# Cross-attention and quantized FFN: x2 centred by a centred context, squares on ScalarE, tokens turned in bf16 inside layer 1

### What does this kernel compute?

```
def _align_one(small, large):          # context, layernorm(x)
    D = _pairwise_euclidean(small, large)
    R = _dtw_cost(D)
    i_idx, j_idx, valid = _backtrack(R, T_small, T_large)
    contrib = small[i_idx] * valid[:, None]
    return zeros((T_large, d)).at[j_idx].add(contrib)

x = x + _xattn(ctx_1024, _layernorm(x))                    # called x2 below
x = x + _ffn(_layernorm(x), w1, b1, w2, b2)
# _ffn: h = relu(quant_linear(x, w1, b1)); quant_linear(h, w2, b2)
# quant_linear: s = max(x) / 255 over ALL of x; q = clip(round(x / s), 0, 255)
```

### What does the change do?

The context rows are made to have mean zero by ACT in the first stage (sum, then subtraction), and the negative mean of each token of x is put into an extra row of the path, row 77, against a row of ones in the context, so that the product gives x2 with mean zero at once. The variance is then the mean of squares, which ACT takes, and DVE takes no statistics of x2. A row of the path is now one interval: columns are clamped between two limits (POOL) and compared with themselves (DVE). The means are computed by one more product for each batch, kept, and added back in layer 2 by ACT (`whole`) before POOL may use a tile of x2. Normalizing, turning and copying leave the x2 stage: the rows of x2 are scaled and rounded in place (POOL and DVE; the first batch by ACT and DVE) and turned as bf16 between the matmuls of layer 1, one batch ahead. PE turns the last weights after the pieces of the path and not before them. The step is spread over partitions by one product where there were two. POOL waits for the first bias before it scales tokens. The core of the diff:

```diff
+        H = [big[:, (n + 2) % 4 * NF * S:((n + 2) % 4 + 1) * NF * S].rearrange("p (f s) -> p f s", f=NF) for n in range(4)]
...
+            sp.wait_ge(x_means_ready, 1)
+            sp.dma_start(mean_dram, mean_rows[:, :]).then_inc(x_means_out, 16)
+            sp.wait_ge(x_means_out, 16)
+            sp.wait_ge(ways_on, 1)
+            sp.dma_start(R[T:T + 1, 0:6 * S], mean_dram[0:6 * Q].rearrange("n (o p) -> o (n p)", o=1)).then_inc(mean_rows_in, 16)
+            sp.dma_start(COST[T:T + 1, S:3 * S], mean_dram[6 * Q:NT].rearrange("n (o p) -> o (n p)", o=1)).then_inc(mean_rows_in, 16)
...
-
-                    pool.wait_ge(path_ready, b)
...
-                    pool.wait_ge(differences_held, b - 1)
-                    pool.wait_ge(gathered, Q * (b - 1))
-                g.tensor_tensor(path[b % 2], spans[0], spans[1], ALU.mult).then_inc(path_ready, 1)
...
+            pool.wait_ge(row_scales_ready, 1)
+            pool.wait_ge(bias1_ready, 1)
+            pool.wait_ge(x2_spilled, 16 * B)
+            for b in range(1, B):
+                for q in range(Q):
+                    ins = g.tensor_scalar(X[:, b, q, :], X[:, b, q, :], norm[:, 3, b * Q + q:b * Q + q + 1], MAGIC, ALU.mult,
+                                          ALU.add)
+                ins.then_inc(tokens_scaled, 1)
...
-                pool.wait_ge(x2_back[odd], (pair + 1) * 16)
                 for q in range(Q):
+                    pool.wait_ge(x2_whole, pair * (2 * Q) + (odd * Q + q + 1))
...
+                if b >= 2:
+                    act.wait_ge(context_summed, b - 1)
+                a.activation(ybuf[0:T, 1 + b % 2, :], ctx_rows[0:T, b, :], ID, accum_out=csum[0:T, 0, b:b + 1]).then_inc(context_summed, 1)
+            act.wait_ge(context_summed, B)
...
+            a.activation(cmean[0:T, 0:B * B:B + 1], csum[0:T, 0, :], ID, scale=1.0 / D).then_inc(context_means, 1)
+            act.wait_ge(context_means, 2)
+            for b in range(B):
+                a.activation(ctx_rows[0:T, b, :], ctx_rows[0:T, b, :], ID, bias=csum[0:T, 1, b:b + 1]).then_inc(context_centred, 1)
...
-                for q in range(Q):
-                    a.activation(ybuf[:, q, :], X[:, b, q, :], ID, bias=small[:, b % 2, 6, q:q + 1],
-                                 scale=small[:, b % 2, 5, q:q + 1]).then_inc(y2_ready, 1)
-                    if q == 1 and b + 1 < B:
-                        root(b + 1, B + b + 2)
-                for k in range(K):
-                    act.wait_ge(y2_turned, b * K + k + 1)
-                    a.activation(Y2T[:, b, k, :], bank[k][:, :], ID).then_inc(y2_copied, 1)
-
...
+            def square(n):
+                act.wait_ge(x2_ready, n + 1)
+                if n >= 2:
+                    act.wait_ge(squared, n - 1)
+                a.activation(bank[1 + n % 2][:, :], X[:, n // Q, n % Q, :], ACT.Square, accum_out=norm[:, 1, n:n + 1]).then_inc(squared, 1)
...
+            for n in range(26):
+                square(n)
+            root2(B + 1, 0, 24)
+            for n in range(26, NT):
+                square(n)
+            act.wait_ge(means_done, 1)
+            a.activation(mean_b, bank[0][0:B, :], ID).then_inc(means_out, 1)
+            root2(B + 2, 24, NT)
+            act.wait_ge(row_scales_ready, 1)
+            for q in range(2):
+                a.activation(Z0[:, q, :], X[:, 0, q, :], ID, bias=magic[:, :], scale=norm[:, 3, q:q + 1]).then_inc(first_scaled, 1)
+            act.wait_ge(tokens_turned, 1)
+            a.activation(XQ[:, 0, :, 256:512], bank[7][:, :].bitcast(BF16).rearrange("p (k s) -> p k s", k=K),
...
             act.wait_ge(x2_spilled, 16 * B)
             for n in range(B):
-                if n == 2:
-                    act.wait_ge(tokens_rounded, B)
...
+            def whole(i):
+                act.wait_ge(x2_back[i % 2], 16 * (i // 2 + 1))
+                for q in range(Q):
+                    a.activation(XB[:, i % 2, q, :], XB[:, i % 2, q, :], ID, bias=mean2[:, q, order[i]:order[i] + 1]).then_inc(x2_whole, 1)
...
                                      bias=magic[:, :], scale=qsc[:, 1, 1:2]).then_inc(hidden_scaled, 1)
+                if i >= 1:
+                    whole(i - 1)
+            whole(B - 1)
...
+            dve.wait_ge(columns_ready, 64)
+            link(v.scalar_tensor_tensor(out=span[0:T, :, :], in0=ps[:, 1, :].unsqueeze(1).broadcast_to([T, 2, P]), scalar=0.0,
+                                        in1=bases[0:T, :, :], op0=ALU.is_gt, op1=ALU.mult))
+            v.scalar_tensor_tensor(out=span[0:T, 0, :], in0=ps[:, 0, :], scalar=-1.0, in1=span[0:T, 0, :], op0=ALU.mult,
+                                   op1=ALU.add).then_inc(vector_step, 1)
...
+            link(v.tensor_reduce(limits[0:T, :, :], span[0:T, :, :].rearrange("p n (c b) -> p n b c", b=B), AX, ALU.max))
+            v.tensor_scalar(limits[0:T, 1, :], limits[0:T, 1, :], -1.0, FAR + CW + 1, ALU.mult, ALU.add).then_inc(limits_ready, 1)
+            dve.wait_ge(limits_ready, 1)
+            link(v.tensor_scalar(path[0][0:T, :], columns[0:T, :], limits[0:T, 0, 0:1], limits[0:T, 1, 0:1], ALU.min, ALU.max))
...
             def on_path(b):
-
-                c3, sp3 = codes_and_ends(b)
-                if b >= 1:
-                    dve.wait_ge(path_ready, b)
-                for n, op in ((0, ALU.is_ge), (1, ALU.is_le)):
-                    ins = v.tensor_tensor(spans[n].rearrange("p (c j) -> p c j", c=C), c3, sp3[n], op)
-                ins.then_inc(compared, 1)
+                if b:
+                    dve.wait_ge(clamped, b)
+                v.tensor_tensor(path[b][0:T, :], path[b][0:T, :], columns[0:T, :], ALU.is_equal).then_inc(path_ready, 1)
...
-                    n = b * Q + q
-                    if b < B:
-                        dve.wait_ge(gathered, n + 1)
-                        v.tensor_tensor_reduce(X[:, b, q, :], bank[4 + n % 4][:, :], X[:, b, q, :], 1.0, -3.0e38,
-                                               ALU.add, ALU.max, rmax[:, b % 2, q:q + 1]).then_inc(x2_ready, 1)
-                    if p >= 0:
...
-                    dve.wait_ge(differences_ready, 2 * b + 2)
-                    v.tensor_scalar(both_spans, both_spans, 1.0, 0.0, ALU.min, ALU.max).then_inc(differences_held, 1)
+            for n in range(NT):
+                b, q = n // Q, n % Q
+                dve.wait_ge(gathered, n + 1)
+                v.tensor_tensor_reduce(X[:, b, q, :], bank[4 + n % 4][:, :], X[:, b, q, :], 1.0, -3.0e38,
...
+                                       ALU.add, ALU.max, norm[:, 0, n:n + 1]).then_inc(x2_ready, 1)
+                if q == 1 and b + 2 < B:
+                    on_path(b + 2)
+                if n >= 24 and n < 31:
+                    norm_step(n - 24, 0, 24)
...
 
                 v.tensor_reduce(ymax[:, NT + n:NT + n + 1], src, AX, ALU.max).then_inc(max_ready, 1)
-                dve.wait_ge(max_turned, n + 1)
-                link(v.tensor_reduce(qrow[:, 0:1], bank[7][0:1, 0:P], AX, ALU.max))
-                link(v.tensor_scalar(qrow[:, 1:2], qrow[:, 0:1], EPS_Q, 1.0 / 255.0, ALU.max, ALU.mult))
-                v.reciprocal(qrow[:, 2:3], qrow[:, 1:2]).then_inc(step_ready, 1)
                 dve.wait_ge(step_spread, n + 1)
-                v.tensor_copy(qsc[:, n, :], bank[6][:, 0:2]).then_inc(step_copied, 1)
-                dve.wait_ge(step_copied, n + 1)
+                link(v.tensor_reduce(qsc[:, n, 0:1], bank[7][:, 0:P], AX, ALU.max))
+                link(v.tensor_scalar(qsc[:, n, 0:1], qsc[:, n, 0:1], EPS_Q, 1.0 / 255.0, ALU.max, ALU.mult))
+                v.reciprocal(qsc[:, n, 1:2], qsc[:, n, 0:1]).then_inc(step_known, 1)
+                dve.wait_ge(step_known, n + 1)
...
+            v.tensor_scalar(norm[:, 3, :], norm[:, 4, :], qsc[:, 0, 1:2], None, ALU.mult).then_inc(row_scales_ready, 1)
+            dve.wait_ge(row_scales_ready, 1)
+            for q in (2, 3):
+                link(v.tensor_scalar(Z0[:, q, :], X[:, 0, q, :], norm[:, 3, q:q + 1], MAGIC, ALU.mult, ALU.add))
+            dve.wait_ge(weights_turned, 2 * NF)
+            v.tensor_scalar(wqb[:, 2:4, :], Z0[:, 2:4, :], MAGIC, 0.0, ALU.subtract, ALU.max).then_inc(tokens_rounded, 1)
+            dve.wait_ge(first_scaled, 2)
+            v.tensor_scalar(wqb[:, 0:2, :], Z0[:, 0:2, :], MAGIC, 0.0, ALU.subtract, ALU.max).then_inc(tokens_rounded, 1)
             link(v.tensor_scalar(aff[:, 0, :], wsc[:, 1, 0:NF], qsc[:, 0, 0:1], None, ALU.mult))
+            dve.wait_ge(tokens_turned, 2)
+            v.tensor_copy(XQ[:, 0, :, 0:256], bank[6][:, :].bitcast(BF16).rearrange("p (k s) -> p k s",
+                                                                                  k=K)).then_inc(tokens_copied, 1)
             dve.wait_ge(biases_in, 32)
             on_grid(aff[:, 1, :], bcol[:, 0:NF], aff[:, 0, :], [aff[:, 2 + i, :] for i in range(4)], bias1_ready)
...
+            def tokens_down(b):
+                dve.wait_ge(tokens_scaled, b)
```

(250 more changed lines are left out.)

124 lines of the change are left out of this document (37 added, 87 removed).

### Where does the old version spend its time?

The page is one execution under the profiler, slowest core; times in us unless marked ns, Lnnn a source line. Parts: engine busy times, 40 slices in busy tenths (PEclk is TensorE's granted clock), DMA queues, the critical chain, the costliest instruction groups (busy, mean ns, idle before and its releaser), DMA issues.

```text
span 538.1 us, 6231 instructions
## 1 busy us (share of the span) xinstructions
PE 386.4 (72%) x1754; PEld 193.1 (36%) x1775; DVE 413.2 (77%) x1394; ACT 307.5 (57%) x400; POOL 163.1 (30%) x133
## 2 busy tenths in 40 slices
PE   2988881320013444899876999999998999999765
PEld 2645440110011212446444444444443444444322
DVE  5899884999999985599997269966676767777052
ACT  2655546960003445127787999899897993415050
POOL 2044360000000000243407200000000199999947
PEclk9998986555555555559986999999999999999978
DMA  8997944034000000033340578720002379898924
GB/s 277 334 318 130 185 64 68 2 141 172 1 0 1 1 1 1 1 156 158 157 176 1 234 286 339 302 88 0 0 1 79 110 315 379 310 381 320 358 109 156
DMA packets 33680, 82.18 MB, mean 153 GB/s; under 512 B 15366, under 2 KB 15622, under 8 KB 26742
## 3 DMA queue, kind: packets, MB, share of 16 engines
q1 hardware_dynamic: 33126, 81.90, 43.8%
q10 hardware_dynamic: 528, 0.00, 0.0%
HBM read 45.46 MB, written 36.43 MB: 152 GB/s over the span
## 4 chain that ended last, share of the span: by engine, by line
DVE 30%; PE 29%; DMA 12%; issue 10%; POOL 8%; SPq 5%; ACT 4%; ACTq 0%; POOLq 0%; DVEq 0%
PE bank L1126 21%; POOL w1q_store L451 6%; DMA cost_dram<-big 4%; PE bank L1086 4%; DVE big L834 4%; DVE big L760 4%; DVE big L768 2%; DMA big<-in_x 2%; DVE big L877 2%; SPq L293 2%; POOL w1q_store L446 2%; DVE stats L886 2%; DVE part L808 2%; DVE big L770 2%; ACT big L603 2%
## 5 line engine op out<-in xcount | busy, mean ns | idle before, releaser
L1126 PE MATMUL bank<-xq_store,w1q_store 128*128 (+1 forms) x503 | 111.3, 382 | 4.4 <-DVE xq_store L934 3.9
L1163 PE MATMUL bank<-w2q_store,xq_store 128*128 128x512 bf16 x438 | 98.2, 383 | 8.0 <-DVE xq_store L962 7.5
L592 ACT ACTIVATE big<-bank,aff 128x512 f32<-128x512 f32 x128 | 96.7, 795 | 10.4 <-PE bank L1126 2.3
L603 ACT ACTIVATE big<-big,magic,qsc 128x2048 f32<-128x2048 f32 (+1 forms) x35 | 64.9, 1936 | 48.6 <-DMA big<-h_dram 45.8
L446 POOL TENSOR_TENSOR w1q_store<-w1q_store,ctx_rows 128x512 f32<-128x512 f32 x32 | 52.3, 1666 | 130.7 <-DMA ctx_rows<-b_dram 129.8
L947 DVE TENSOR_REDUCE hmax<-big x30 | 67.3, 2281 | 17.5 <-ACT big L592 17.5
L962 DVE TENSOR_SCALAR xq_store<-big 128x2048 bf16<-128x2048 f32 (+1 forms) x35 | 56.8, 1655 | 24.7 <-ACT big L603 24.7
L1126 PEld LDWEIGHTS bank<-xq_store,w1q_store 128*128 128x128 bf16 x512 | 50.3, 98 | 65.0 <-issue 5.7
L1060 PE MATMUL bank<-walked,walk 128*128 128x1 bf16 x91 | 16.9, 186 | 69.2 <-DVE big L834 69.1
L1163 PEld LDWEIGHTS bank<-w2q_store,xq_store 128*128 128x128 bf16 x448 | 43.8, 98 | 62.5 <-DVE xq_store L962 9.9
L432 POOL TENSOR_TENSOR big<-big 77x528 f32<-77x528 bf16 x7 | 8.3, 1186 | 165.9 <-DVE big L859 140.1
(11 more groups left out here) (134 smaller groups left out, 618.9 us busy)
## 6 DMA issues: line engine op xcount, KB each, us to landing
h_dram<-big SPq DMA_DIRECT2D x16, 1024.0 KB, 3.9
big<-h_dram SPq DMA_DIRECT2D x16, 1024.0 KB, 7.9
x_dram<-big SPq DMA_DIRECT2D x8, 1024.0 KB, 3.8
w1q_store<-x_dram SPq DMA_DIRECT2D x8, 1024.0 KB, 5.3
big<-in_x SPq DMA_DIRECT2D x7, 1024.0 KB, 12.3
out<-w1q_store SPq DMA_DIRECT2D x7, 1024.0 KB, 5.2
xq_store<-in_L_ffn_w SPq DMA_DIRECT2D x2, 2048.0 KB, 17.1
xq_store<-in_L_ffn_w SPq DMA_DIRECT2D x1, 4096.0 KB, 12.9
```

Source lines behind the costliest of these rows:

```text
L592: a.activation(H[:, n % 4, f, :], bank[(f + 4) % 8][:, :], ACT.Relu, bias=aff[:, 1, f:f + 1], scale=aff[:, 0, f:f + 1]).then_inc(hidden_re ...
L603: a.activation(H[:, i % 4, f:f + m, :], H[:, i % 4, f:f + m, :], ID, bias=magic[:, :], scale=qsc[:, 1, 1:2]).then_inc(hidden_scaled, 1)
L1126: last = t.matmul(bank[(f + 4) % 8][:, :], W1[:, k, f * P:f * P + P], tokens(k), start=(k == 0), stop=(k == K - 1))
L1163: last = t.matmul(bank[4 * odd + q][:, :], HQ[:, odd, f, q * P:q * P + P], W2[:, f, :], start=(f == 0), stop=(f == NF - 1))
```

### How fast was the old version?

| | |
|---|---|
| median of 3 runs | 542.48 us (541.53 to 546.48) |
| profiled execution | 540.03 us, its span 538.1 us |
| PE busy | 386.4 us (72%) |
| DVE busy | 413.2 us (77%) |
| ACT busy | 307.5 us (57%) |
| POOL busy | 163.1 us (30%) |
| row statistics of x2 on DVE (32 tiles) | 21.3 us |
| normalizing on ACT (32 tiles), copying turned tiles on ACT (32) | 24.1 us, 16.5 us |
| turning in float32 on PE (128) | 22.7 us |

### Faster or slower?

Run time went up by 2.9%.

The changed kernel took 559.48 us (median of 4 runs, 559.05 to 560.72), beside 544.0 us for the kernel before in the same measurement. The ratio is 1.0288, with a 95% interval of 1.023 to 1.0346. The prediction was 537 us, faster.

What follows compares the result with a forecast made beforehand. PE's float32 products were taken to bound the x2 stage, PE layer 1, POOL and the transfers back layer 2. Layer 1's earlier end, spread and kernel end summed to 8.5 + 1 - 4 = 5.5 us saved: 537 us, range 529 to 546.

Steps and rivals of the forecast that it cites:

- PE's products bound the x2 stage: x2 stage: with statistics, normalizing and turning gone, it rests on PE's float32 products, 40 where there were 32.
- the rest up to layer 1: After the last x2 product: variance, step, first batch and its turning take about 10 us, layer 1 starting near 275 us.
- 14 slow and 26 fast products take 47.5 us: x2 stage on PE: 14 products at the low clock and 26 faster ones, 47.5 us in all, to 264.5 us.
- The path ready 4 us earlier, at 217 us: Before the x2 products: the path is ready some 4 us earlier, at about 217 us.
- PE stalls for batch 1 at the start of layer 1: Layer 1, after six tiles (5 us): PE waits until 282 us for batch 1, scaled by POOL from about 277 us.
- The 112 turns inside layer 1 cost 7 us: Layer 1 on PE: 112 transposes at an estimated half of 118 ns each at the high clock, 7 us.
- The shorter spread gives 1 us: Spreading the step after layer 1, which would end near 396 us: the shorter spread saves another 1 us.
- The end loses 4 us: End of layer 2: ACT adds batch 6's means after scaling batch 7's hidden tiles, moving POOL's last sums by some 4 us.
- The strongest way to the other side: Layer 1: turns and POOL's scaling stall PE 2 us per batch, 552 us; slower by over 1% had chance 0.12.

Runs made afterwards that it cites:

- four runs with small edits of the changed kernel: Changed kernel plus, singly: a bf16 product behind each x2 product, 1.0609; seven means products left out, 1.0026; 20-product bf16 burst, 0.980; 16 unused turns per batch, 0.999.

### Why was the prediction wrong?

The main cause of the loss is TensorE's clock in the x2 stage. The change took the float32 turning out from between the float32 products, and what was left, 40 products of 78x512, ran at a granted clock of 0.50 (1.2 GHz) from the first to the last: 71.5 us at 1.79 us each. A burst of 20 unused bf16 products before the first of them, with nothing added between them, brought the granted clock to 1.00 (2.4 GHz), the 40 products to 35.6 us, and the kernel from 2.9% slower to 2.0% faster than the kernel before (528.66 us in two executions, ratio 0.980 with an interval of 0.9706 to 0.9895).

Point by point:

- **PE's products bound the x2 stage: right.** The chain of waits stands on them from 221.3 to 292.8 us, DVE waits 42.3 us for them, and the rest up to layer 1 took 8.8 us, where about 10 us was forecast from the last product.
- **"14 slow and 26 fast products take 47.5 us": this step failed.** Both prices were right, about 1.74 us for a product at the lower clock (1.79 measured) and 0.9 us at the higher one (0.89 measured with the burst); the number of slow ones was not, for all 40 were slow. The step left the rise of the clock where the trace of before has it, some 24 us after the first product, and gave no reason why it should come there without the turns. In that trace it came between 244 and 245 us, some 3 us after the first float32 turns (241.33 us), which the change removes. Forty products took 71.5 us, 24 us more than forecast, and 537 + 24 = 561 us is about what was measured. The turns' part was shown by putting 16 unused ones behind each batch: the clock rose at about the end of the first 16, and the kernel took 539.15 us, ratio 0.999. The products of the means are not what holds the clock down: with seven of eight left out the other products still took 54.95 us at 0.50.
- **The path ready 4 us earlier, at 217 us: nearly right, but not seen in the start time.** From the end of the backward walk to the first product it was 10.5 us before (210.20 to 220.69 us) and 7.5 us after (213.80 to 221.30 us), 3 us less. The walk itself ended 3.6 us later in the trace of after, and at 209.0 to 211.6 us in four runs with small edits of the changed kernel, where the same 7.5 us led to a first product at 216.5 to 219.1 us in three of them; why it ends at different times is open.
- **PE stalls for batch 1 at the start of layer 1: did not come.** POOL's first four tiles and DVE's rounding were done at 308.1 us, PE came to them at 309.5 us. PE was late itself, with layer 1's first 24 matmuls at 7.88 us, the clock at 0.50 for the first 4.4 us of them and at 1.00 only from 307 us. In the runs with small edits PE waited for those tokens 0.3 us at most.
- **The 112 turns inside layer 1 cost 7 us: right.** Eight took 0.45 us, so 14 groups take 6.3 us; layer 1 grew from 111.7 us to 119.5 us, and its slower start can account for the rest.
- **The shorter spread gives 1 us: too much.** At the end of layer 1, from PE's first instruction of the spread to ACT's first use of the step, it was 1.6 us before and 1.0 us after. From the last tile of layer 1 to POOL's first operation it was 24.1 us before and 24.3 us after, so nothing of that came through there.
- **The end loses 4 us: right.** POOL waited 11.52 us for ACT to add the means of batch 6, which ACT does behind its last hidden tiles; against POOL's start in layer 2 its sums came 3.4 us later, and 3.5 to 6.1 us later in the runs with small edits.

The strongest way to the other side that had been named, stalls of PE at the turns inside layer 1, was not the one that came: those turns stand in the chain without a wait.

Two things stay open. What it is in these products that leaves the clock low was not varied: their float32 type, their 78 rows, or something else. The float32 type alone is not shown to be the reason: early in the kernel before, float32 products of 128x512 on 128 rows ran from 74.35 us, behind 16 float32 turns, and the clock, at 0.50 from 74 to 77 us, rose to 1.00 at 77 us while they ran. And the same burst was not tried on the kernel before, where 12 slow products stand to gain an estimated 10 us (20.85 us less 12 x 0.9) against the 7.0 us of the burst, so how much of the 2.0% is due to the change itself is not shown.

The Trainium skill's page "TensorE: Matmul & The Clock Gate", in "What's actually happening", says that the throttled state is the default and that activity releases it. The two levels of that page agree with the traces here, 0.50 and 1.00. Read as a rule on the busy time of the records it does not agree: 71.5 us of records without a gap left the clock at 0.50 here, and the measurement decides.

### What carries over to other kernels?

Before taking work off TensorE, look up in the windows of the profile what the engine did just before its clock rose, and ask whether that work is what the change removes; a busy share of 100% does not say that the clock is up. Where a stage is left with float32 products like these alone, and the windows show it at the lower clock, a short burst of dense bf16 products ahead of it can pay: here 7.0 us of them saved 35.9 us of the stage's products. Price each product at both levels, since the difference (1.79 to 0.89 us, 36 us for the 40) was larger than the 22.7 us of turning that the change took from between them.

### What did the runs show of the hardware that was not expected?

Float32 products of 78x512 kept PE busy for 71.5 us at a granted clock of 0.50 and did not raise it, but the same products held a clock of 1.00 for 35.6 us once a burst of 20 bf16 products had raised it. One bf16 product of 128x512 behind each of the 32 products did not raise it in 85 us (571.2 us in all), while 16 float32 turns of 128x128 in a row, 3.61 us, did. So what the clock did next depended here on the level it was at, and on how the other work was placed: the same bf16 products did not raise it one at a time (32 of them), and did as 20 in a row ahead of the float32 products.
